# Starting a Mamba scan after one of four input blocks, with the others made as pieces beside the scan

## The chip, the cores and the metric

The kernel runs on one core of a Trainium2 chip. The metric is the device time of one execution in microseconds. Before the change the median of three runs is 771.96 us (771.34 to 772.03).

## What is computed

The reference is a small network of two layers on 16 images of 24 x 24 tokens with 32 channels (L = 576 tokens an image). Layer 0 is a convolutional mixer and a recurrent step over tokens; layer 1 is a bidirectional Mamba block and a mixture of eight experts. Each part adds to the residual x. The change concerns the Mamba block alone, which runs once over the tokens and once over the reversed tokens:

```python
xz = x @ in_w.T
xc, z = jnp.split(xz, 2, axis=-1)                    # 64 channels each
xc = silu(causal_conv4(xc) + conv_b)
dt, Bm, Cm = jnp.split(xc @ x_w.T, ...)              # 2, 16 and 16 columns
dt = softplus(dt @ dt_w.T + dt_b)
h[t] = exp(dt * A) * h[t-1] + dt * Bm * xc           # 16 states a channel
y = (sum over states of h * Cm + xc * D) * silu(z)
return y @ out_w.T
```

## The kernel before, in words

**Layout.** All 128 partitions of a Mamba tensor are 64 channels in two directions. An image has 16 states, and one state of one image is one *tile* of 128 x 576; there are 256 tiles, `n = 16 * image + state`. The four images whose index has the same value of `b // 4` form a *block*: XC (conv output) and GZ (gate) of a block are 128 x 2304.

**Head.** After the third layer norm (`ln_pe`, `ln_dve`, called with n = 3) GpSimd writes a reversed copy XNR of the normed input XN (line 567). TensorE then makes eight conv units and eight z units, two for each block (`conv_unit`, line 1235; `z_unit`, line 1250). A conv unit is 32 matmuls of 32 rows by 64 columns, four taps times four groups times two directions, over 288 columns into four PSUM banks; a z unit is 8 such matmuls. ScalarE takes each unit out with a SiLU (`conv_out`, line 684; `z_out`, line 688). The order is written out by hand in `STAGES` (line 327), which also puts in the rows of images 0 and 1: the step size matmul (`v_rows`), the B and C rows (`bc_rows`), and the splitting of these rows into three bf16 parts (`take_high`, `take_middle` on TensorE, with copies between them on VectorE, lines 933 to 943). The loop of the scan starts on TensorE when all units are out (lines 1290 to 1293).

**Scan.** For each tile: TensorE spreads the state's B row over the partitions into one of three pairs of PSUM banks (`spread_b`, lines 1302 and 1303), VectorE multiplies it by DTX (`inputs_on_dve`, line 952), ScalarE makes the decay exp(dt * A) (`decay`, line 734) into one of three buffers, VectorE scans (line 964) into one of 14 slots. For the tiles with state 3, 7, 11 and 15 GpSimd makes the input from a B row that a DMA has spread (line 584), the decay goes into the PSUM pair, and VectorE scans from there (line 959). GpSimd multiplies two states at a time by their C rows, which DMAs spread into five buffers (`weigh`, line 591). TensorE adds each weighted state into a fourth PSUM pair (`add_state`, by `pair_matmul`, line 196), and VectorE multiplies the finished image by the gate (`gate_image`, line 969). An image's step sizes and rows are made two images ahead, at state 6 (`V_AFTER`) and state 10 (`BC_AFTER`), through the same three PSUM pairs.

**What sets the order.** All engines run a loop over n, written by hand, with counting semaphores. `USERS` (line 282) lists who takes a PSUM pair, in order; each user gets the pair that is expected to be free first (`released`), and `wait_place` waits for its owner. A tile is `late` when its pair comes free so late that its product is made directly before its own scan and not a scan earlier; TensorE then issues its spread behind the additions of that step, otherwise ahead of them. TensorE runs two tiles ahead of the scan (`AHEAD`), GpSimd's inputs four (`POOL_AHEAD`). SP issues all loads and stores of rows (lines 512 to 544), GpSimd the step sizes of later images (`step_sizes`, line 569).

**After the scan** the output projection (line 1348), the last norm, the router and the experts follow (lines 1337 to 1413).

Of the kernel before, what the change touches and what calls it, by code (L numbers as in the profile page):

```python
# [7 lines left out]
L = H * W  # L8
HALF = L // 2
# [31 lines left out]
NT = L // 32 * J  # L41

# [25 lines left out]
def build_program(nc, x_in, main_in, front_in, rows_in, experts_in, toeplitz_in, out):  # L68
# [3 lines left out]
    with ctx:  # L72
# [23 lines left out]
        BIG = sb("big", [128, 4 * T2])  # L96
# [4 lines left out]
        def big(cols):  # L101
            v = BIG[:, pos[0]:pos[0] + cols]
            pos[0] += cols
            assert pos[0] <= 4 * T2
            return v
# [29 lines left out]
        DECAY = [big(L) for _ in range(3)]  # L135
# [3 lines left out]
        XNR = BIG[:, pos[0]:pos[0] + N]  # L139
        TMP = [big(L) for _ in range(2)]  # L140
        MORE = big(2 * L)
# [13 lines left out]
        SLOT_PAIR = ([RING[:, 2 * i * L:2 * (i + 1) * L] for i in range(4)] + [MORE] +  # L155
                     [XN[:, 2 * i * L:2 * (i + 1) * L] for i in range(2)])
# [14 lines left out]
        PREPARED = 2  # L171
# [55 lines left out]
        xcw_set, sel_set, turned = sem("xcw_set"), sem("sel_set"), sem("turned")  # L227
        conv_mm, xc_set, z_mm, z_set = sem("conv_mm"), sem("xc_set"), sem("z_mm"), sem("z_set")
# [8 lines left out]
                                                       sem("scanned"))  # L237
        weighted, y_added, gated_y = sem("weighted"), sem("y_added"), sem("gated_y")
# [43 lines left out]
        USERS = []  # L282
        for n in range(NTILES):
            if n // DS + PREPARED < B and n % DS == V_AFTER:
                USERS.append(("v", n // DS + PREPARED))
            if n // DS + PREPARED < B and n % DS == BC_AFTER:
                USERS.append(("bc", n // DS + PREPARED))
            USERS.append(("tile", n))

        def released(user):  # L290

            kind, i = user
            if kind == "tile":
                return i + 1
            return (i - PREPARED) * DS + (V_AFTER - 0.7 if kind == "v" else BC_AFTER + 2.0)

        HELD, PLACES, OWNER_AHEAD = [None] * 3, {}, {}
        for user in USERS:
            place = min(range(3), key=lambda p: -1 if HELD[p] is None else released(HELD[p]))
# [7 lines left out]
        def wait_place(engine, user):  # L307
# [4 lines left out]
            engine.wait_ge({"tile": scanned, "v": v_set, "bc": low_set}[kind], i + 1)  # L312
# [11 lines left out]
        def image(t, i):  # L324
            return t[:, i * L:(i + 1) * L]

        STAGES = [("conv", 0, 0), ("conv", 1, 1), ("conv", 2, 0), ("rows", 0, 1), ("conv", 3, 0), ("high", 0, None),
                  ("conv", 4, 0), ("middle", 0, None), ("step sizes", 0, None), ("conv", 5, 1), ("conv", 6, 0),
                  ("conv", 7, 1), ("z", 0, 0), ("rows", 1, 1), ("z", 1, 0), ("high", 1, None), ("z", 2, 0),
                  ("middle", 1, None), ("z", 3, 0), ("z", 4, 1), ("z", 5, 0), ("z", 6, 1), ("z", 7, 0)]  # L330
        QUADS = [(kind, i) for kind, i, q in STAGES if q is not None]
        QUAD_OF = {(kind, i): q for kind, i, q in STAGES if q is not None}

        def scratch(b):

            return TMP[b % 2] if b > 0 else SLOT[DS // 2 - 1]

        def wait_quad(engine, user):

            mine = [u for u in QUADS[:QUADS.index(user)] if QUAD_OF[u] == QUAD_OF[user]]  # L340
            if mine:
                kind, i = mine[-1]
                engine.wait_ge({"conv": xc_set, "z": z_set, "rows": low_set}[kind], i + 1)
# [157 lines left out]
        def _(sp):  # L501
# [8 lines left out]
            sp.dma_start(EWB, experts_in).then_inc(experts_loaded, 16)  # L510
# [22 lines left out]
            for b in range(PREPARED):  # L533
                store_rows(b)
            for n in range(-POOL_AHEAD, NTILES):
                m = n + POOL_AHEAD
                if m < NTILES and m % DS == 0:
# [1018 lines left out]
```

## Time and profile before

| | us |
|---|---|
| median of three runs | 771.96 |
| the profiled execution | 776.96 |
| its span, first to last instruction | 775.2 |
| busy: TensorE, VectorE, GpSimd, ScalarE | 637.2, 625.9, 470.1, 365.4 |

In the rows below PE is TensorE, PEld its weight loads, DVE VectorE, ACT ScalarE, POOL GpSimd, SP the engine that issues DMAs. A row of a timeline has the start in us from the span's start, the time from the start of the first to the end of the last of the instructions that it merges, the engine, the line, the operation, output and inputs by the program's names, the shapes, the count, and in brackets the idle time of the engine before it and what ended that. L964 is line 964.

### The profile page before, as it was taken

Reading aid. Unit: us, or ns where it says so; the run is one execution under the profiler, and the core shown is the slowest. Engines: PE = TensorE matmul, PEld = TensorE weight load, DVE = VectorE, ACT = ScalarE, POOL = GpSimd, SP = SyncE. Lnnn points to the kernel's source line nnn. Section 1 sums busy time; section 2 is a strip of 40 time slices with the busy share of each in tenths; the row PEclk is TensorE's granted clock in tenths of the full one; section 3 lists DMA queues with packets and bytes.
Section 4 is the critical chain, followed back from the end, with each engine's and each line's share of the span. In section 5 each row is a group of like instructions: output and inputs, shape, how many; then the busy total and the mean of one; then the engine's idle time right before and its main releaser. Section 6 shows DMA issues by size and latency. Waiting matters only on the chain. (4 is left out here: it accounts for less than half of the span.)

```text
span 775.2 us, 14062 instructions
## 1 busy us (share of the span) xinstructions
PE 637.2 (82%) x5592; PEld 399.8 (52%) x5598; DVE 625.9 (81%) x683; ACT 365.4 (47%) x583; POOL 470.1 (61%) x239
## 2 busy tenths in 40 slices
PE   7899779978749888888888888888888887796695
PEld 4787436645415545545545545545545544452242
DVE  4376974233169999999999999999999999978765
ACT  3222246653676556556556556556556554312000
POOL 2000000001129999999999999999999999960000
PEclk9999989987977999999999999999999999998677
DMA  8500000000079878987778888977977877800001
GB/s 352 250 3 3 1 2 1 1 2 2 9 186 219 213 200 202 221 205 203 225 201 204 223 201 200 227 200 202 225 201 204 222 204 191 224 3 1 1 18 47
DMA packets 35490, 110.44 MB, mean 142 GB/s; under 512 B 6816, under 2 KB 8992, under 8 KB 35040
## 3 DMA queue, kind: packets, MB, share of 16 engines
q1 hardware_dynamic: 35200, 108.71, 53.0%
q8 instruction: 44, 0.72, 0.4%
q0 software_dynamic: 224, 0.83, 0.3%
q14 instruction: 22, 0.18, 0.1%
HBM read 105.97 MB, written 3.54 MB: 141 GB/s over the span
## 5 line engine op out<-in xcount | busy, mean ns | idle before, releaser
L591 POOL TENSOR_TENSOR ring<-ring,big 128x1152 f32<-128x1152 f32 x74 | 193.8, 2632 | 7.9 <-DVE ring L964 7.9
L196 PE MATMUL banks<-ring,main_params 128*128 128x288 f32 x592 | 173.8, 422 | 0.6 <-POOL ring L591 0.6
L734 ACT ACTIVATE big<-big,small 128x576 f32<-128x576 f32 x192 | 142.5, 765 | 28.9 <-DVE ring L964 15.8
L952 DVE TENSOR_TENSOR banks<-banks,big 128x576 f32<-128x576 f32 x192 | 141.0, 741 | 8.3 <-PE banks L1303 8.3
L964 DVE TENSOR_TENSOR_SCAN ring<-big,banks 128x576 f32<-128x576 f32 x111 | 146.0, 1337 | 1.5
L1302 PE MATMUL banks<-big,selectors 96*128 96x512 bf16 x192 | 73.4, 393 | 63.3 <-DVE ring L964 32.9
L196 PEld LDWEIGHTS banks<-ring,main_params 128*128 128x128 f32 x592 | 105.2, 191 | 36.1 <-issue 4.0
L567 POOL COPY big<-normed 128x288 f32<-128x288 f32 x8 | 3.0, 430 | 175.1 <-DVE normed L493 175.1
L591 POOL TENSOR_TENSOR normed<-normed,big 128x1152 f32<-128x1152 f32 x36 | 94.5, 2632 | 0.6 <-DVE normed L964 0.5
L734 ACT ACTIVATE banks<-big,small 128x576 f32<-128x576 f32 x64 | 47.5, 742 | 77.4 <-DVE ring L964 44.4
L196 PE MATMUL banks<-normed,main_params 128*128 128x288 f32 x288 | 83.5, 420 | 0.0
L1302 PEld LDWEIGHTS banks<-big,selectors 96*128 96x128 bf16 x192 | 18.6, 97 | 111.9 <-DVE ring L964 52.3
L964 DVE TENSOR_TENSOR_SCAN normed<-big,banks 128x576 f32<-128x576 f32 x54 | 71.2, 1337 | 0.8
L584 POOL TENSOR_TENSOR ring<-big 128x576 f32<-128x576 f32 x37 | 52.2, 1410 | 14.3 <-DMA big<-bc_rows 14.3
L196 PE MATMUL banks<-big,main_params 128*128 128x288 f32 x208 | 59.6, 416 | 0.0
L196 PEld LDWEIGHTS banks<-normed,main_params 128*128 128x128 f32 x288 | 51.0, 190 | 16.7 <-issue 1.9
L1215 PE MATMUL banks<-big,main_params 128*128 128x90 f32 (+4 forms) x208 | 51.6, 368 | 0.1
L959 DVE TENSOR_TENSOR_SCAN ring<-banks,ring 128x576 f32<-128x576 f32 x37 | 49.6, 1340 | 0.0
L591 POOL TENSOR_TENSOR big<-big 128x1152 f32<-128x1152 f32 x18 | 47.3, 2630 | 0.3 <-DVE big L959 0.3
L398 PE MATMUL banks<-idle 128*128 128x128 bf16 (+1 forms) x154 | 40.9, 311 | 6.4 <-DVE big L1035 2.4
L639 ACT ACTIVATE big<-banks 128x90 f32<-128x90 f32 (+4 forms) x104 | 34.5, 332 | 19.1 <-PE banks L1215 12.8
L196 PEld LDWEIGHTS banks<-big,main_params 128*128 128x128 f32 x208 | 37.3, 190 | 12.0 <-issue 0.9
(192 smaller groups left out, 1005.6 us busy)
## 6 DMA issues: line engine op xcount, KB each, us to landing
big<-bc_rows SPq DMA_DIRECT2D x256, 288.0 KB, 4.4
big<-bc_rows SPq DMA_DIRECT2D x128, 144.0 KB, 4.5
big<-toeplitz_in SPq DMA_DIRECT2D x1, 3584.0 KB, 25.0
big<-toeplitz_in SPq DMA_DIRECT2D x1, 2560.0 KB, 15.6
bc_rows<-big SPq DMA_DIRECT2D x16, 144.0 KB, 3.6
big<-toeplitz_in SPq DMA_DIRECT2D x1, 1536.0 KB, 10.3
residual<-x_in SPq DMA_DIRECT2D x2, 576.0 KB, 5.8
out<-big SPq DMA_DIRECT2D x16, 72.0 KB, 1.8
```

What stands on the lines that cost most here:

```text
L196: last = nc.tensor.matmul(PS[rows, 2 * p + a, 0:HALF], lhsT, rhs[:, bass.ds(at + a * HALF, HALF)], start=start, stop=stop, skip_group_chec ...
L398: nc.tensor.matmul(PS[:, bank, 0:cols], IDLE[:, 0:128], IDLE[:, 0:cols], start=True, stop=True)
L567: nc.gpsimd.tensor_copy(there, XN[:, j * L + a * HALF:j * L + (a + 1) * HALF][:, ::-1]).then_inc(turned, 1)
L584: nc.gpsimd.tensor_tensor(SLOT[n % SLOTS], BT[m % 3], DTX[n // DS % 2], ALU.mult).then_inc(u_pool, 1)
L591: nc.gpsimd.tensor_tensor(slots, slots, CT[k % 5], ALU.mult).then_inc(weighted, 1)
L639: nc.scalar.activation(at_step(YP, k, 1, images_of(h)), step_place(k, h), ACT.Sigmoid).then_inc(rec_y[h], 1)
L734: nc.scalar.activation(out, DT[b % 3], ACT.Exp, scale=ANEG[:, s:s + 1]).then_inc(decay_set, 1)
L952: nc.vector.tensor_tensor(u, u, DTX[n // DS % 2], ALU.mult).then_inc(u_dve, 1)
L959: nc.vector.tensor_tensor_scan(slot, place, slot, 0.0, ALU.mult, ALU.add).then_inc(scanned, 1)
L964: nc.vector.tensor_tensor_scan(slot, DECAY[m % 3], place, 0.0, ALU.mult, ALU.add).then_inc(scanned, 1)
L1215: nc.tensor.matmul(step_place(k, h), par("vt"), at_step(YP, k, 0, images_of(h)), start=False, stop=True, skip_group_check=True).then_inc(r ...
L1302: nc.tensor.matmul(PS[:, 2 * place, :], lhsT, SPLIT[b % 4][:, 0:BANK], start=True, stop=True)
```

## The change

- Only block 0 (two z units, then two conv units) is made ahead of the scan. The conv units read XN backwards instead of the copy XNR, which is gone; GpSimd's copies too.
- The rows of image 0 alone are made ahead of the scan; softplus of image 0 reads PSUM, its step sizes are added and multiplied on VectorE and not on GpSimd.
- The other three blocks are made in 12 conv pieces and 12 z pieces of two PSUM banks (two groups, both directions), at the tiles in CONV_AT and Z_AT. A piece takes one of the three PSUM pairs. ScalarE copies it out at once without SiLU, and one SiLU of 2304 columns for a block follows later (XC_SILU_AT, Z_SILU_AT), with a table load before and after it.
- The rows of image 1 are made at tiles 4 and 11, those of image 2 at 15 and 18, later ones as before.
- ScalarE makes the decays of VectorE's tiles four tiles ahead of the scan, into five buffers; two of them and a scratch lie in the place of the expert weights, which are loaded after the scan. Decays of the two kinds of tiles count on different semaphores.
- Two slot pairs move out of XN, which must stay whole until the last piece.

```diff
-        DECAY = [big(L) for _ in range(3)]
+        DECAY = [big(L) for _ in range(3)] + [EWB[:, i * L:(i + 1) * L] for i in range(2)]
...
+        V_AT = [None, 4, 15] + [(b - 2) * DS + V_AFTER for b in range(3, B)]
+        BC_AT = [None, 11, 18] + [(b - 2) * DS + BC_AFTER for b in range(3, B)]
+        CONV_AT = [2, 8, 21, 24, 66, 72, 82, 88, 130, 136, 146, 152]
+        Z_AT = [34, 40, 50, 56, 98, 104, 114, 120, 162, 168, 178, 184]
+        XC_SILU_AT = {31: 1, 95: 2, 159: 3}
+        Z_SILU_AT = {79: 1, 143: 2, 207: 3}
...
+            if kind == "bc":
+                return BC_AT[i] + 2.0
+            return {"v": V_AT, "z": Z_AT, "conv": CONV_AT}[kind][i] - 0.7
...
# SP
-            sp.dma_start(EWB, experts_in).then_inc(experts_loaded, 16)
...
-            for b in range(PREPARED):
-                store_rows(b)
+            store_rows(0)
+            sp.wait_ge(rows_stored[0], 16)
             for n in range(-POOL_AHEAD, NTILES):
                 m = n + POOL_AHEAD
...
+                if n == 10:
+                    store_rows(1)
+                if n == 17:
+                    store_rows(2)
...
+            sp.wait_ge(scanned, NTILES)
+            sp.wait_ge(dt_set, B)
+            sp.dma_start(EWB, experts_in).then_inc(experts_loaded, 16)
# GpSimd
-            step_sizes(0)
+            pool.wait_ge(dtx_set, 1)
# ScalarE
+            def conv_piece_out(i, p):
+                j, a, h = piece(i)
+                act.wait_ge(conv_mm, 2 + i + 1)
+                nc.scalar.activation(four(XC, j, a)[:, 2 * h:2 * h + 2, :], pair(p), ACT.Identity,
+                                     bias=par("convb")).then_inc(xc_out, 1)
...
+            def late_silu(t, j, done):
+                nc.scalar.activation(whole(t, j), whole(t, j), ACT.Silu).then_inc(done, 1)
+                nc.scalar.preload_act_table_set("natural_log_exp_and_others")
...
+                for d in range(2 if m == 0 else 0):
+                    decay(d)
+                if m + 2 in DVE_TILES:
+                    decay(m + 2)
+                if m in POOL_TILES:
                     decay(m)
-                if m // DS + 1 < B and 4 <= m % DS < 8:
+                if m in Z_AT:
+                    z_piece_out(Z_AT.index(m), place_of(("z", Z_AT.index(m))))
+                if m in CONV_AT:
+                    conv_piece_out(CONV_AT.index(m), place_of(("conv", CONV_AT.index(m))))
...
# VectorE, image 0
+            dve.wait_ge(sp_set, 1)
+            dve.wait_ge(v_set, 1)
+            nc.vector.tensor_tensor(DT[0], DT[0], scratch(0), ALU.add).then_inc(dt_set, 1)
...
+            nc.vector.tensor_tensor(DTX[0], DT[0], image(XC, 0), ALU.mult).then_inc(dtx_set, 1)
# TensorE
+            def both_ways(c, j, start, stop):
+                forth = XN[c, j * L + start:j * L + stop]
+                back = XN[c, (j + 1) * L - stop:(j + 1) * L - start][:, ::-1]
+                return enumerate((forth, back))
+            def conv_taps(j, a, groups, bank):
+                for k in (3, 2, 1, 0):
                     first = max(a * HALF, DC - 1 - k)
+                    for g in groups:
+                        c = slice(C * g, C * (g + 1))
+                        for d, src in both_ways(c, j, first - (DC - 1) + k, (a + 1) * HALF - (DC - 1) + k):
+                            last = nc.tensor.matmul(PS[d * DI:(d + 1) * DI, bank + g - groups[0], first - a * HALF:HALF],
+                                                    XCW[c, k * DI:(k + 1) * DI], src,
+                                                    start=k == DC - 1, stop=k == 0)
...
+            pe.wait_ge(ln_out, 2 * 3 + 1)
+            z_taps(0, 0, ALL, 0, (0,))
+            pe.wait_ge(ln_out, 2 * 3 + 2)
+            z_taps(0, 0, ALL, 0, (1,)).then_inc(z_mm, 1)
+            z_taps(0, 1, ALL, 4, (0, 1)).then_inc(z_mm, 1)
+            pe.wait_ge(xcw_set, 1)
+            for a in range(2):
+                pe.wait_ge(z_out, a + 1)
+                conv_taps(0, a, ALL, 4 * a)
...
+                if m in CONV_AT:
+                    wait_place(pe, ("conv", CONV_AT.index(m)))
+                    conv_part(CONV_AT.index(m), place_of(("conv", CONV_AT.index(m))))
...
+                if m in Z_AT:
+                    wait_place(pe, ("z", Z_AT.index(m)))
+                    z_part(Z_AT.index(m), place_of(("z", Z_AT.index(m))))
                 if m in DVE_TILES and not late(m):
                     spread_b(m)
```

## Rows read from the trace of the kernel before

**Rows 1.** Busy time by stretch: us, PE, PEld, DVE, ACT, POOL, granted clock, DMA

```profile
427.00:456.00 29.00, 24.52 (x106) 15.58 (x106) 28.82 (x30) 16.84 (x26) 28.92 (x15) 1.00 0.80 209
...
182.00:184.00 2.00, 1.62 (x32) 1.13 (x40) 0.00 (x0) 0.00 (x0) 1.35 (x4) 0.59 0.00 0
```

**Rows 2.** Timeline of POOL: the first weighing and the last two

```profile
229.04 2.62 POOL L591 TENSOR_TENSOR ring<-ring,big 128x1152 f32<-128x1152 f32 x1 [7.13 <-DVE ring L964]
...
685.41 5.20 POOL L591 TENSOR_TENSOR ring<-ring,big 128x1152 f32<-128x1152 f32 x2 [0.39 <-DVE ring L964]
```

**Rows 3.** Timeline of DVE: third norm, start of the scan, last scan

```profile
178.91 2.62 DVE L493 TENSOR_TENSOR normed<-normed,banks 128x1152 f32<-128x1152 f32 x2 [0.78 <-PE banks L437]
...
224.37 1.43 DVE L952 TENSOR_TENSOR banks<-banks,big 128x576 f32<-128x576 f32 x2 [7.07 <-PE banks L1303]
...
240.50 0.77 DVE L952 TENSOR_TENSOR banks<-banks,big 128x576 f32<-128x576 f32 x1 [1.21 <-PE banks L1303]
...
686.50 1.33 DVE L959 TENSOR_TENSOR_SCAN ring<-banks,ring 128x576 f32<-128x576 f32 x1
```

**Rows 4.** Timeline of ACT between norm and scan

```profile
186.32 1.22 ACT L686 ACTIVATE big<-banks,main_params 128x1152 f32<-128x1152 f32 x1 [7.76 <-PE banks L1245]
...
188.26 1.22 ACT L686 ACTIVATE big<-banks,main_params 128x1152 f32<-128x1152 f32 x1 [0.72 <-PE banks L1245]
...
199.26 1.28 ACT L715 ACT_TABLE_LOAD   x1
...
200.55 0.68 ACT L699 ACTIVATE ring<-big 128x576 f32<-128x576 f32 x1
```

**Rows 5.** Timeline of PE between norm and scan

```profile
182.38 0.76 PE L1245 MATMUL banks<-normed,conv_weights 32*64 32x288 f32 x4 [2.94 <-POOL big L567]
...
190.01 1.24 PE L196 MATMUL banks<-big,w_dt 128*128 128x288 f32 x4
...
191.08 1.13 PE L196 MATMUL banks<-big,main_params 128*128 128x288 f32 x4
...
192.15 0.47 PE L1245 MATMUL banks<-normed,conv_weights 32*64 32x288 f32 x4
...
192.17 0.47 PE L1245 MATMUL banks<-big,conv_weights 32*64 32x288 f32 x4
...
194.27 0.43 PE L196 MATMUL banks<-big,neg_ident 96*64 96x288 bf16 x2
```

**Rows 6.** DMA issues, median us to landing

```profile
big<-bc_rows SPq DMA_DIRECT2D x256, 288.0 KB, 4.4
...
bc_rows<-big SPq DMA_DIRECT2D x16, 144.0 KB, 3.6
```

**Rows 7.** Timeline of PE in the middle of the scan

```profile
439.14 0.38 PE L1302 MATMUL banks<-big,selectors 96*128 96x512 bf16 x1
...
440.26 1.24 PE L196 MATMUL banks<-big 128*128 128x288 f32 x4 [0.71 <-DVE big L969]
...
441.34 1.13 PE L196 MATMUL banks<-ring,main_params 128*128 128x288 f32 x4
...
442.31 0.38 PE L1302 MATMUL banks<-big,selectors 96*128 96x512 bf16 x1
...
457.77 0.39 PE L1302 MATMUL banks<-big,selectors 96*128 96x512 bf16 x1 [0.38 <-DVE ring L959]
```

**Rows 8.** Timeline of DVE in the same stretch

```profile
441.39 0.74 DVE L952 TENSOR_TENSOR banks<-banks,big 128x576 f32<-128x576 f32 x1
...
446.46 0.74 DVE L952 TENSOR_TENSOR banks<-banks,big 128x576 f32<-128x576 f32 x1
...
447.29 1.35 DVE L964 TENSOR_TENSOR_SCAN normed<-big,banks 128x576 f32<-128x576 f32 x1
...
459.54 0.74 DVE L952 TENSOR_TENSOR banks<-banks,big 128x576 f32<-128x576 f32 x1
460.19 2.58 DVE L964 TENSOR_TENSOR_SCAN ring<-big,banks 128x576 f32<-128x576 f32 x2
```

More of the change, by code:

```diff
@@ L103, in big @@
             pos[0] += cols
-            assert pos[0] <= 4 * T2
+            assert pos[0] <= BIG_W
             return v
@@ L138, in build_program @@
         STAGE = [big(L)[64:128, :] for _ in range(3)]
-        XNR = BIG[:, pos[0]:pos[0] + N]
-        TMP = [big(L) for _ in range(2)]
-        MORE = big(2 * L)
+        TMP = [big(L), EWB[:, 2 * L:3 * L]]
+        MORE = [big(2 * L) for _ in range(3)]
         pos[0] = 0
@@ L281, in build_program @@
         DVE_TILES = [n for n in range(NTILES) if n % DS not in POOL_U]
[L282 to L288, printed above, removed]
+        V_AT = [None, 4, 15] + [(b - 2) * DS + V_AFTER for b in range(3, B)]
[4 more added lines that the diff above has]
+        Z_SILU_AT = {79: 1, 143: 2, 207: 3}
+        AT_TILE = {n: [("tile", n)] for n in range(NTILES)}
+        for b in range(1, B):
+            AT_TILE[V_AT[b]].insert(0, ("v", b))
+            AT_TILE[BC_AT[b]].insert(0, ("bc", b))
+        for i, n in enumerate(Z_AT):
+            AT_TILE[n].insert(0, ("z", i))
+        for i, n in enumerate(CONV_AT):
+            AT_TILE[n].insert(0, ("conv", i))
+        USERS = [user for n in range(NTILES) for user in AT_TILE[n]]
         def released(user):
@@ L311, in wait_place @@
             kind, i = OWNER_AHEAD[user]
-            engine.wait_ge({"tile": scanned, "v": v_set, "bc": low_set}[kind], i + 1)
+            if kind == "z":
+                engine.wait_ge(z_out, 2 + i + 1)
+            elif kind == "conv":
+                engine.wait_ge(xc_out, 2 + i + 1)
+            else:
+                engine.wait_ge({"tile": scanned, "v": v_set, "bc": low_set}[kind], i + 1)
+                if kind == "bc":
+                    engine.wait_ge(staged, i + 1)
         def late(n):
@@ L325, in image, with wait_xc, piece @@
             return t[:, i * L:(i + 1) * L]
[L327 to L332, printed above, removed]
-        def scratch(b):
[L336 to L343, printed above, removed]
+        def wait_xc(engine, b):
+            if b < GROUPS:
+                engine.wait_ge(xc_out, 2)
+            else:
+                engine.wait_ge(xc_silu, b // GROUPS)
+        def scratch(b):
+            return TMP[b % 2]
+        def piece(i):
+            return 1 + i // 4, i // 2 % 2, i % 2
         def first_chunk(k):
@@ L705, in softplus @@
                 else:
[L706 removed]
+                    act.wait_ge(sp_step, 3 * b + 2)
                     nc.scalar.activation(scratch(b), scratch(b), ACT.Ln, bias=1.0).then_inc(sp_set, 1)
[L709 to L720 removed]
+            z_unit_out(0, 0)
+            z_unit_out(1, 1)
+            conv_out(0, 0)
+            conv_out(1, 1)
+            nc.scalar.preload_act_table_set("natural_log_exp_and_others")
+            nc.scalar.activation(AEXP, par("alog"), ACT.Exp).then_inc(aexp_set, 1)
+            act.wait_ge(v_mm, 1)
+            nc.scalar.activation(img(scratch(0), 0), pair(0), ACT.Abs, bias=par("dtb")).then_inc(sp_step, 1)
+            act.wait_ge(sp_step, 1)
+            nc.scalar.activation(scratch(0), scratch(0), ACT.Exp, scale=-1.0).then_inc(sp_step, 1)
+            nc.scalar.activation(img(DT[0], 0), pair(0), ACT.Relu, bias=par("dtb")).then_inc(v_set, 1)
+            act.wait_ge(sp_step, 2)
+            nc.scalar.activation(scratch(0), scratch(0), ACT.Ln, bias=1.0).then_inc(sp_set, 1)
+            act.wait_ge(high_set, 1)
+            nc.scalar.activation(img(STAGE[0], 0, slice(0, 64)), pair(1, slice(64, 128)), ACT.Copy).then_inc(staged, 1)
             def decay(n):
@@ L1259, in v_rows, with z_part, conv_part @@
+            def z_part(i, p):
+                j, a, h = piece(i)
+                z_taps(j, a, (2 * h, 2 * h + 1), 2 * p, (0, 1)).then_inc(z_mm, 1)
+            def conv_part(i, p):
+                j, a, h = piece(i)
+                conv_taps(j, a, (2 * h, 2 * h + 1), 2 * p)
             def v_rows(b, p):
```

209 lines of the change are left out of this document (92 added, 117 removed).

## The prediction, on record before the result

> **What bounds the kernel now.** I read four views in this order: the busy time by stretch, to find the bound of the long scan stage; the two ends of that stage on GpSimd and VectorE; the order of work between the third layer norm and the first scan; and one image in the middle of the scan, TensorE beside VectorE. In the middle of the scan VectorE is busy for 28.82 us of 29, GpSimd for 28.92, TensorE for 24.52 and ScalarE for 16.84 [rows 1]. GpSimd weighs the first pair of states at 229.04 and ends at 690.61, and just before that it waits for VectorE again [rows 2]; VectorE makes its first product at 224.37 and ends its last scan at 687.83 [rows 3]. So two engines fill the scan, with GpSimd right behind VectorE at both ends, and neither has room to take back a delay: a wait of VectorE moves the end. Ahead of the scan VectorE does next to nothing: the norm ends at 181.53, the first product follows at 224.37 after a wait of 7.07 us [rows 3]. Those 43 us are TensorE and ScalarE making all four blocks. After the scan 84.6 us remain (775.2 less 690.6); the change leaves their order as it is.
>
> **The head, now one block.** The norm ends at 181.53 [rows 3]. The eight z matmuls of a half are a quarter of a conv unit, and a unit takes 1.94 us, the distance of two conv SiLUs that wait for TensorE [rows 4]; so z of the first half ends near 181.8 (its forward direction was made a half norm earlier), z of the second at 182.3. SiLU, at most 1.22 [rows 4]: 183.0. Conv 0 needs that SiLU and its banks: 184.9; conv 1: 186.9; its SiLU: 188.1. The step sizes' and B/C matmuls take 2.14 together (190.01 to 192.15 [rows 5]): 190.3. On ScalarE the table load (1.28) and four softplus steps (0.68 each) [rows 4] end at 192.3. VectorE copies (0.75; a product of that size took 0.77 [rows 3]) and TensorE subtracts (0.43 [rows 5]) by turns: 192.2. Then VectorE adds DT, copies the low part and makes DTX, three operations at 0.75: 194.5. A dozen hand-overs and small operations make it 195.3, against 224.37: the first product comes **29 us earlier**. 
>
> SP now waits for the landing of the first rows' store alone (staged near 193.5, 3.6 us later at 197.1) before any load; everything on SP is behind that wait. B of tile 3 and the first C then need 4.4 each, their issues close together [rows 6]: 201.5 and about 203. VectorE reaches tile 3 some 6 us after its first product, so B costs it 0.5 us (0 to 1.5). GpSimd starts weighing at 203 and has 461.6 us of work (229.04 to 690.61 [rows 2]): it can end at **664.6** at the earliest. Its step sizes of image 0 went to VectorE and are in the head's sum.
>
> **The pieces beside the scan.** A piece has half a unit's matmuls, but also half its array tiles at work (two groups in two directions, not four in two). If those run together as the eight do, a conv piece still takes 1.94 us; 0.97 is the lower end, 3.94 the upper, if the directions of one group come one after the other. I take 1.94, as the row is of the same matmuls, and 0.49 for a z piece. A change between the full array and 32x64 tiles costs about 0.10: 1.07 from the last full-array group to conv (191.08 to 192.15 [rows 5]) against 0.97 from one to the next (441.34 to 442.31 [rows 7]). So 2.14 a conv piece, 0.69 a z piece.
>
> By the Trainium skill, TensorEngine Tiling (Array Packing), Key Properties, a change of tiling mode drains the engine. The row agrees in kind, with 0.10 us; were the whole matmul group to end first (1.13 long, not 0.97), each change would be 0.16 and the sum 1.5 us longer.
>
> A piece stands in TensorE's queue ahead of the spread and the add of its tile, and takes one of three PSUM pairs, so the spread of that tile becomes a late one, behind the add. (By the diff's own rule there are 82 late tiles instead of 56.) VectorE then makes the product directly before its scan, and that pair costs 0.83 instead of 0.65 (446.46 to 447.29 against 459.54 to 460.19 [rows 8]): 0.18 each. Two positions occur in images 4, 5, 8, 9 (conv) and 2, 3, 6, 7, 10, 11 (z):
> - Tile 2. The pair comes free where the spread now runs, 457.77 [rows 7]. Conv to 459.9, an accumulation of about 1.05 (1.08 and 0.97 at 440.26 and 441.34 [rows 7]) to 460.95, the spread of 0.43 to 461.4. VectorE would make that product after the next scan (1.3), at 459.54 plus 1.3, 460.8 [rows 8]. It waits 0.6, plus 0.18: **0.8**. A z piece ends before 458.5, and only the 0.18 remains.
> - Tile 8. Conv runs from 439.14 to 441.2, the image's first two accumulations take 2.05 (440.26 to 442.31), the spread (0.38 and its short second matmul) 0.43 [rows 7]: 443.7. VectorE is ready at 441.39 plus 1.3, 442.7 [rows 8]. It waits **1.0**; with z, 0.1.
>
> Four images at 1.8 are 7.2 us, six at 0.3 are 1.8. Image 0: conv 0 fills TensorE before the first scans (0.7, with TensorE at 1.2 GHz there); B of tile 3, 0.5; conv 1 at 1.2 GHz takes 3.94, then 2.05 and 0.43, in all 6.4 after scan 5, while VectorE has two scans, 2.6: 3.8. Its present wait of 1.21 at 240.50 [rows 3] goes. Together 3.8. Image 1: conv 2 gets its pair only when the last copy of image 2's rows is out, about as scan 19 ends; 2.14, 1.05 and 0.43 stand against a product and a scan (1.95): 1.65. The step sizes behind it, 0.4; conv 3 as at tile 8, 1.0; three late tiles, 0.5. Together 3.6. All pieces: **16.4 us** of VectorE.
>
> **What is hidden.** ScalarE gains 24 small copies (about 0.7 each) and six SiLUs of 2304 columns with two table loads: about 2.4 and 2 x 1.28, 5 us [rows 4]. The decays now stand four tiles ahead, 4 x 1.81 (28.9 over 16) or 7.2 us, so this is covered; without that cover every SiLU would hold VectorE. More decay buffers alone gain nothing: VectorE waits for no decay now. The expert weights' load moves on SP's queue from the start to behind the last scan, where only the output stores follow it; the output projection, the last norm and the router stand between and cover it; uncovered, it would cost what of its landing lies past the router. On the same queue the stores of the rows of images 1 and 2 now stand among the C loads (five buffers, so each load leads by up to ten tiles) and hold up none in time.
>
> **Sum.** 29 earlier, 16.4 given back: 12.6. The scan ends on VectorE at 675.2 and on GpSimd 2.8 later, above its 664.6, so VectorE holds the end. 776.96 (span 775.2) becomes 764.4 in the profiled execution; the runs' median stands 5.0 below it: 771.96 becomes **759.4 us**.
>
> **Rivals.**
> - The pieces are hidden: TensorE has 4.5 us idle an image against 4.3 for two conv pieces, and GpSimd's late start lends VectorE some lead. Then GpSimd's 664.6 decides, 26 us gained: 746. Against it, the idle time lies behind the spreads that the pieces push back. 0.20.
> - The head stays at 1.2 GHz: 24 earlier, 764.4. For: gaps between z, SiLU and conv; against: none near 2.94 us. 0.07.
> - TensorE becomes the bound in conv images (24.5 plus 4.3 of 28.9) and its backlog doubles the waits, 16.4 more: 776 at worst, 771 as the likeliest, about no change. 0.06.
> - **Slower:** the two directions of one group, now issued next to each other (before, four groups of one direction came first), don't run together. A conv piece is 3.94, twelve times 2.0 more on VectorE: 783. It decides from 3.05 us a piece on (12.6 over 12, plus 2.0). Against: both directions (normed and its reversed copy in big) start 0.02 us apart now [rows 5]. 0.07.
> - ScalarE's SiLUs aren't covered: six times 5 us, 789. 0.03.
>
> My forecast has 0.57. Within 0.2% (1.5 us) is about what a measurement can tell from no change. Faster: 0.57, 0.20, 0.07 and a third of the 0.06, 0.86; slower 0.11; same 0.03. The range runs from the hidden case, 745, over the forecast's own (751 to 768, from the bounds of the head and of the piece) to 769; it leaves out the slower cases and some of the backlog.
>
> **What would show it.** The first product near 195; the first weighing near 203; conv pieces of 1.9 to 2.1 us; waits of VectorE for the spread at tiles 2 and 8 of conv images and a few us in images 0 and 1, none for decays; GpSimd idle some 10 us. A first product after 200, pieces over 3 us, or GpSimd without idle time would prove me wrong.

## The result, and the profile after

The changed kernel's median is 768.78 us (765.87 to 771.95, 6 runs) against 772.0 for the kernel before beside it, ratio 0.994 (0.9917 to 0.9964); in a second set of runs it is 767.94 (10 runs), ratio 0.9916 (0.9886 to 0.9947). So it is 0.6 to 0.8% faster. The forecast was 759.4: the sign held, the time lies at the upper edge of the range, and more than half of the gain did not arrive. Runs of one kernel lie some us apart, and the longer ones have the lower mean granted clock of TensorE (762.4 us at 0.96, 770.7 at 0.946).

Two traces of each kernel, by stage (us, from the timeline of VectorE; the last column is the span):

| kernel | norm ends | first product | last scan ends | span |
|---|---|---|---|---|
| before, the trace shown ahead | 181.53 | 224.37 | 687.83 | 775.2 |
| before, second trace | 180.65 | 222.40 | 685.57 | 772.6 |
| changed | 181.74 | 195.78 | 679.37 | 766.5 |
| changed, second trace | 180.87 | 194.91 | 678.42 | 765.5 |

From the norm to the first product the time fell from 42.8 to 14.0 us, or by the second pair from 41.75 to 14.0. From the first product to the last scan it rose from 463.5 to 483.6: 20.1 us given back (20.3 by the second pair), where the forecast has 16.4. Behind the last scan there are 87.4 and 87.0 before, 87.1 and 87.1 after.

VectorE of the changed kernel (its timeline; "x2" is two instructions in a row, the bracket the idle time ahead of them and what ended it):

```profile
179.12 2.62 DVE L509 TENSOR_TENSOR normed<-normed,banks 128x1152 f32<-128x1152 f32 x2 [0.48 <-PE banks L453]
...
195.78 1.43 DVE L1007 TENSOR_TENSOR banks<-banks,big 128x576 f32<-128x576 f32 x2
...
200.39 0.77 DVE L1007 TENSOR_TENSOR banks<-banks,big 128x576 f32<-128x576 f32 x1 [0.68 <-PE banks L1364]
...
216.74 1.43 DVE L1007 TENSOR_TENSOR banks<-banks,big 128x576 f32<-128x576 f32 x2 [5.91 <-PE banks L1364]
...
242.50 0.77 DVE L1007 TENSOR_TENSOR banks<-banks,big 128x576 f32<-128x576 f32 x1 [1.83 <-PE banks L1364]
...
245.82 0.76 DVE L1028 TENSOR_TENSOR big<-big,banks 128x576 f32<-128x576 f32 x1 [0.28 <-PE banks L194]
...
250.31 1.43 DVE L1007 TENSOR_TENSOR banks<-banks,big 128x576 f32<-128x576 f32 x2 [1.22 <-PE banks L1364]
...
276.29 0.74 DVE L1028 TENSOR_TENSOR big<-big,banks 128x576 f32<-128x576 f32 x1
...
327.64 0.77 DVE L1007 TENSOR_TENSOR banks<-banks,big 128x576 f32<-128x576 f32 x1 [0.51 <-PE banks L1364]
...
339.83 1.43 DVE L1007 TENSOR_TENSOR banks<-banks,big 128x576 f32<-128x576 f32 x2 [1.10 <-PE banks L1364]
...
678.03 1.34 DVE L1014 TENSOR_TENSOR_SCAN ring<-banks,ring 128x576 f32<-128x576 f32 x1
```

These answer to [rows 3]. The wait of 7.07 us ahead of the first product is gone. In its place VectorE waits for a spread (L1364) behind each conv piece: 0.68 at tile 2 and 5.91 at tile 8 of image 0, 1.83 and 1.22 in image 1, and 0.51 with 1.10 in images 4, 5, 8 and 9 (one image stands for the four). No wait is for a decay. The wait of 1.21 us of before stood at the point where the 5.91 stands now, between scans 7 and 8 of image 0, and has gone into it (without any piece there 1.84 remain, as a run below shows).

TensorE in image 0 (timeline), then its windows (busy time, granted clock as a share of 2.4 GHz, DMA share, GB/s):

```profile
195.66 4.10 PE L1302 MATMUL banks<-normed,conv_weights 32*64 32x288 f32 x32
...
208.40 4.10 PE L1302 MATMUL banks<-normed,conv_weights 32*64 32x288 f32 x32 [4.06 <-DVE ring L1020]
212.42 2.29 PE L194 MATMUL banks<-big 128*128 128x288 f32 x4
214.50 1.95 PE L194 MATMUL banks<-ring,main_params 128*128 128x288 f32 x4
216.29 0.38 PE L1363 MATMUL banks<-big,selectors 96*128 96x512 bf16 x1
...
238.88 2.17 PE L1302 MATMUL banks<-normed,conv_weights 32*64 32x288 f32 x32 [0.73 <-ACT big L699]
240.98 1.24 PE L194 MATMUL banks<-big,main_params 128*128 128x288 f32 x4
```

```profile
204.00:208.00 4.00, 0.34 (x2) 0.74 1.04 233
208.00:212.00 4.00, 3.60 (x32) 0.50 1.02 225
212.00:216.00 4.00, 4.00 (x15) 0.50 1.05 236
```

TensorE stands idle for 4.06 us until scan 5 frees a pair of banks (L1020), and then has piece 1, the D product (xc times D) and the first accumulation in a row, all at 1.2 GHz: 4.10, 2.29 and 1.95 us. The spread for which VectorE waits comes behind all three, at 216.29. The same kind of piece at 2.4 GHz, at 238.88, takes 2.10 to the next matmul.

GpSimd (timeline), answering to [rows 2]:

```profile
203.56 2.63 POOL L608 TENSOR_TENSOR ring<-ring,big 128x1152 f32<-128x1152 f32 x1 [1.44 <-DMA big<-bc_rows]
...
676.96 5.19 POOL L608 TENSOR_TENSOR ring<-ring,big 128x1152 f32<-128x1152 f32 x2 [0.41 <-DVE ring L1020]
```

It weighs from 203.56 to 682.15, 478.6 us for what took 461.6 before [rows 2], so it now waits some 17 us longer, where the forecast has some 10. It ends 2.8 us behind VectorE as before: VectorE still sets the end.

**Where the 20.1 us lie.** The gate product (L1028, before L969) stands once an image. Before, two of them are 28.94 us apart in every image up to the last few:

```profile
265.81 0.74 DVE L969 TENSOR_TENSOR big<-big,banks 128x576 f32<-128x576 f32 x1
...
294.75 0.74 DVE L969 TENSOR_TENSOR big<-big,banks 128x576 f32<-128x576 f32 x1
```

After, the first five distances are 30.47, 29.29, 29.90, 30.98 and 30.35, then 29.29, 29.90, 30.98, 30.36, 29.28 and 29.09, then 28.94 where no piece is left. Up to the first gate 8.6 us are lost (50.04 from the first product, against 41.44), 1.5 in the next distance, 10.0 in all the others. So images 0 and 1 cost about 10.1 us, and images 2 to 11 about 10.0.

### The profile page after: what moved, and what is told of

The parts are those of the page before. It is cut to its first block and busy times, and to the rows that moved or that the text cites. A ratio compares the mean times of both kernels' runs of the same rounds, so it can differ in the third digit from the quotient of the medians.

```text
span 766.5 us, 14111 instructions
## 1 busy us (share of the span) xinstructions
PE 656.9 (86%) x5598; PEld 404.1 (53%) x5598; DVE 625.5 (82%) x678; ACT 393.1 (51%) x617; POOL 465.5 (61%) x229
## 5 line engine op out<-in xcount | busy, mean ns | idle before, releaser
L1007 DVE TENSOR_TENSOR banks<-banks,big 128x576 f32<-128x576 f32 x192 | 140.8, 746 | 16.5 <-PE banks L1364 16.1
L608 POOL TENSOR_TENSOR big<-big 128x1152 f32<-128x1152 f32 x54 | 141.7, 2632 | 5.2 <-DVE big L1020 4.6
L194 PE MATMUL banks<-big,main_params 128*128 128x288 f32 x496 | 143.0, 420 | 0.5 <-DVE ring L1014 0.3
L194 PEld LDWEIGHTS banks<-big,main_params 128*128 128x128 f32 x496 | 87.9, 190 | 31.5 <-issue 5.2
L773 ACT ACTIVATE big<-big,small 128x576 f32<-128x576 f32 x116 | 87.7, 764 | 9.6 <-DVE ring L1020 4.3
L1020 DVE TENSOR_TENSOR_SCAN ring<-big,banks 128x576 f32<-128x576 f32 x67 | 88.8, 1342 | 1.6
L1020 DVE TENSOR_TENSOR_SCAN big<-big,banks 128x576 f32<-128x576 f32 x49 | 64.9, 1343 | 0.8
L773 ACT ACTIVATE experts<-big,small 128x576 f32<-128x576 f32 x76 | 57.6, 763 | 5.3 <-DVE ring L1020 3.2
L1020 DVE TENSOR_TENSOR_SCAN ring<-experts,banks 128x576 f32<-128x576 f32 x44 | 58.6, 1342 | 0.7
L1020 DVE TENSOR_TENSOR_SCAN big<-experts,banks 128x576 f32<-128x576 f32 x32 | 42.7, 1341 | 0.7
L1302 PE MATMUL banks<-normed,conv_weights 32*64 32x288 f32 (+3 forms) x512 | 34.0, 441 | 7.2 <-DVE ring L1020 4.1
```

Of the source, the lines that this page charges most:

```text
L194: last = nc.tensor.matmul(PS[rows, 2 * p + a, 0:HALF], lhsT, rhs[:, bass.ds(at + a * HALF, HALF)], start=start, stop=stop, skip_group_chec ...
L608: nc.gpsimd.tensor_tensor(slots, slots, CT[k % 5], ALU.mult).then_inc(weighted, 1)
L773: nc.scalar.activation(out, DT[b % 3], ACT.Exp, scale=ANEG[:, s:s + 1]).then_inc(done, 1)
L1007: nc.vector.tensor_tensor(u, u, DTX[n // DS % 2], ALU.mult).then_inc(u_dve, 1)
L1020: nc.vector.tensor_tensor_scan(slot, DECAY[m % len(DECAY)], place, 0.0, ALU.mult, ALU.add).then_inc(scanned, 1)
L1302: last = nc.tensor.matmul(PS[d * DI:(d + 1) * DI, bank + g - groups[0], first - a * HALF:HALF], XCW[c, k * DI:(k + 1) * DI], src, start=k ...
```

## The experiments

**One tap of four** (leaves out three taps of the conv of blocks 1 to 3, so that the trace has 8 matmul records for a piece instead of 32):

```
-            def conv_taps(j, a, groups, bank):
+            def conv_taps(j, a, groups, bank, taps=(3, 2, 1, 0)):
...
-                conv_taps(j, a, (2 * h, 2 * h + 1), 2 * p)
+                conv_taps(j, a, (2 * h, 2 * h + 1), 2 * p, (3,))
```

> The changed kernel with one of four taps in the 12 conv pieces (the blocks 1 to 3 of the convolution lack three taps): the pieces keep their PSUM pairs, places in the queues and copies, but TensorE needs about 0.5 us instead of 2.1. Theory (the piece's time ahead of the spread in TensorE's queue): the waits of 0.51 and 1.10 us at tiles 2 and 8 of images 4, 5, 8 and 9 go, those of images 0 and 1 shrink to 2 or 3 us in all; some 10 us less, about 758. Rival (the piece's hold on the pair, or the copy on ScalarE): waits change by less than a third, and the time by under 4 us.

Measured: 754.29 us (751.5 to 755.84), ratio 0.9746 (0.9702 to 0.9789). The waits at tiles 2 and 8 of images 4, 5, 8 and 9 are gone; in image 0 3.16 of the 5.91 us remain, as the chain of D and accumulation still runs at 1.2 GHz (timelines of TensorE and VectorE):

```profile
208.18 1.24 PE L1302 MATMUL banks<-normed,conv_weights 32*64 32x288 f32 x8 [3.82 <-DVE ring L1020]
209.35 2.29 PE L194 MATMUL banks<-big 128*128 128x288 f32 x4
211.43 2.13 PE L194 MATMUL banks<-ring,main_params 128*128 128x288 f32 x4
```

```profile
213.90 1.43 DVE L1007 TENSOR_TENSOR banks<-banks,big 128x576 f32<-128x576 f32 x2 [3.16 <-PE banks L1364]
```

The scan stage is 471.1 us, 7.7 above before's. The waits account for some 3 of that; the rest stays although the pieces have a quarter of their matmuls, and is about what 26 more late tiles cost at the 0.18 us of [rows 8] (4.7). The gate products show it without any wait: the first ten distances are 29.28 or 29.29 us, 0.34 or 0.35 above before's 28.94, and each takes in two late tiles.

```profile
270.82 0.74 DVE L1028 TENSOR_TENSOR big<-big,banks 128x576 f32<-128x576 f32 x1
...
300.10 0.75 DVE L1028 TENSOR_TENSOR big<-big,banks 128x576 f32<-128x576 f32 x1
```

So the length of the pieces causes their waits at tiles 2 and 8, and their places cost 0.18 each beside.

**Idle matmuls in TensorE's pauses up to piece 1** (and the same edit again, with more runs):

```
+            pe.wait_ge(xc_out, 1)
+            keep_warm(4, bank=3)
...
+            keep_warm(2, bank=6)
...
+                keep_warm({5: 3, 6: 3, 7: 10}.get(m, 0), bank=6)
```

> The changed kernel with matmuls on an idle tile in TensorE's pauses from the step sizes' matmuls to conv piece 1 (tile 8). Theory (the granted clock): conv pieces 0 and 1 take about 2.1 us instead of 4.1, the first accumulations 1.1 instead of 2.3, and VectorE's waits of 0.68 and 5.91 us in image 0 become at most 0.2 and about 1.5 to 2; 4 to 5 us less in all, about 764. Rival (the PSUM pair, or GpSimd's late B rows, sets these waits): pieces get shorter, but the waits stay and the time is within 1 us of the changed kernel.

> The kernel with matmuls on idle data in TensorE's pauses up to conv piece 1, unedited, in more rounds, as its first look had four runs. Theory (the idle matmuls hold TensorE at 2.4 GHz for piece 1 and image 1's pieces): 762 to 765 us again, and the wait at tile 8 of image 0 near 3.0. Rival (that the clock held was chance): 766 to 769 us, with the wait near 5.3 in its trace and the granted clock under 0.8 at 208 to 216.

Measured: 763.86 us (4 runs), ratio 0.9877 (0.9841 to 0.9913); again 765.46 (761.83 to 767.76, 6 runs), ratio 0.9904 (0.9874 to 0.9934). Timelines of the first:

```profile
205.04 3.42 PE L414 MATMUL banks<-idle 128*128 128x512 bf16 x10
208.38 2.16 PE L1302 MATMUL banks<-normed,conv_weights 32*64 32x288 f32 x32
```

```profile
212.97 1.43 DVE L1007 TENSOR_TENSOR banks<-banks,big 128x576 f32<-128x576 f32 x2 [3.00 <-PE banks L1369]
```

At 2.4 GHz piece 1 takes 2.16 us and the wait is 3.00 instead of 5.91. That is the clock's share of it in one trace. This traced run has a span 6.9 us shorter than the changed kernel's: 3.0 of that lie in the scan stage (480.6 us), and 3.1 behind the scan (84.04 us), where the kernel is the same. In the second trace the clock did not hold (windows of TensorE), and the wait was 4.96:

```profile
204.00:208.00 4.00, 2.50 (x29) 1.00 1.05 236
208.00:212.00 4.00, 4.00 (x18) 0.50 1.03 235
```

The idle matmuls had ended 1.5 us ahead of the piece there, and TensorE fell to 1.2 GHz within it. So the rival is right for that trace, though not for the median: the idle matmuls held the clock in one of two traces. Whether they help the median stays open, as the interval of the second set overlaps that of the changed kernel's (0.9886 to 0.9947).

**The conv pieces behind image 1, one to each of images 2 to 9 at tile 2, not two to each of images 4, 5, 8 and 9:**

```
-        CONV_AT = [2, 8, 21, 24, 66, 72, 82, 88, 130, 136, 146, 152]
+        CONV_AT = [2, 8, 21, 24, 34, 50, 66, 82, 98, 114, 130, 146]
```

(and the z pieces at tile 8 of images 2 to 12, with one more at tile 14 of image 2).

> The changed kernel with eight conv pieces all at tile 2 of images 2 to 9, and the z pieces at tile 8 (one at tile 14). Theory: a conv piece at tile 2 costs VectorE 0.51 plus 0.18, at tile 8 1.10, so four pieces moved from 8 to 2 give back 4 times 0.6, and z pieces at 8 cost 0.1 to 0.2 each: 2 to 3 us less, about 766. Rival (TensorE's load as a whole, not the place, costs the time): no change within 1 us.

Measured: 770.81 us (762.44 to 772.98, 10 runs), ratio 0.9947 (0.9916 to 0.9979). The waits did what was expected (eight of 0.51 and 0.52, none of 1.10; the scan stage 481.9, 1.7 less), the median did not. The trace is of the run of 762.44 us; the runs near the median have none, so what they lose by comparison isn't shown. With the idle matmuls added:

> The matmuls on idle data in TensorE's pauses up to conv piece 1 of image 0, and the pieces spread over the images so that no image has a second one at tile 8. Theory (two separate terms): the wait of image 0 falls from 5.9 to 3.0 and the four waits of 1.10 become waits of 0.51, so 4.9 from the one (763.9) and 2.4 from the other, less some clock: 760 to 763 us. Rival (the gains of both come from the same thing, TensorE's granted clock as a whole): no faster than the one with the idle matmuls alone, 763.9, within 1 us.

Measured: 767.57 us (762.58 to 769.06, 6 runs), ratio 0.9895 (0.9854 to 0.9936): no sum of two gains. Of the four pieces' waits none is of 1.10 here either, but the idle matmuls did not hold the clock (0.72 at 208 to 212), and image 0 has its wait (VectorE's timeline):

```profile
216.47 1.43 DVE L1007 TENSOR_TENSOR banks<-banks,big 128x576 f32<-128x576 f32 x2 [5.33 <-PE banks L1369]
```

**Idle matmuls behind the scan** (`keep_warm` of 16, 12 and 18 between the router's steps instead of 10, 8 and 6):

> The changed kernel with 22 more matmuls on idle data between the router's steps (16, 12 and 18 instead of 10, 8 and 6), nothing else. Theory (behind the scan TensorE falls to the 1.2 GHz level because it idles 4.7 us ahead of the first expert product): the granted clock of the expert products rises from 0.5 to 0.85 or more, the stretch from the last scan to the end goes from 87 to about 84 us, and the run is 2.5 to 4 us faster (764.5 to 766). Rival (the tail hangs on VectorE's and ScalarE's routing, the clock goes with it by chance): the tail stays within 1 us of 87 and the run within 1 us of 768.8. If the added matmuls get in the way of the router's own: 1 to 3 us slower.

Measured: 768.79 us (10 runs), ratio 0.9942 (0.9919 to 0.9966), no change. From the last scan to the end it took 87.4 us. The gain did not come: TensorE's granted clock was 0.78 at 716 to 720 and 0.50 from 720 to 732, the same slow expert products with 3.34 us of idle time ahead of them instead of 4.65. As an idle time is left, this doesn't show whether it is what lowers the clock. This trace also shows image 1 with another clock (the window of TensorE, and VectorE's timeline):

```profile
240.00:248.00 8.00, 8.00 (x36) 0.57 1.03 228
```

```profile
244.54 0.77 DVE L1007 TENSOR_TENSOR banks<-banks,big 128x576 f32<-128x576 f32 x1 [3.75 <-PE banks L1364]
...
248.22 0.77 DVE L1007 TENSOR_TENSOR banks<-banks,big 128x576 f32<-128x576 f32 x1 [1.47 <-PE banks L1364]
```

In the trace of the changed kernel that window has 1.00 and the waits are 1.83 and under 0.25. A stretch at 1.2 GHz that begins within a piece of image 1 costs 3.4 us, with the kernel unchanged there.

**Decays two tiles ahead in three buffers, as before:**

```
-        DECAY = [big(L) for _ in range(3)] + [EWB[:, i * L:(i + 1) * L] for i in range(2)]
+        DECAY = [big(L) for _ in range(3)]
...
-                for d in range(2 if m == 0 else 0):
-                    decay(d)
-                if m + 2 in DVE_TILES:
-                    decay(m + 2)
-                if m in POOL_TILES:
+                if m < NTILES:
                     decay(m)
```

> The changed kernel with its decays two tiles ahead in three buffers, as they were, in place of four tiles ahead in five. Theory (the forecast's: the lead covers the six SiLUs of 2304 columns with their table loads, about 5 us each): VectorE waits for decays at the six SiLUs. A lead of two tiles is 3.6 us, so 0.5 to 1.5 us each, 3 to 9 in all: 772 to 778 us. Rival (ScalarE has room enough anyway, as it is busy 16.8 of 29 us): no wait for a decay, within 1.5 us of the changed kernel, 768.8.

Measured: 765.68 us (761.98 to 768.28, 4 runs), ratio 0.9897 (0.9846 to 0.9948): not slower. ScalarE's and VectorE's timelines at the first late SiLU:

```profile
260.25 1.28 ACT L724 ACT_TABLE_LOAD   x1
261.54 2.12 ACT L724 ACTIVATE big<-big 128x2304 f32<-128x2304 f32 x1
263.69 1.28 ACT L725 ACT_TABLE_LOAD   x1
264.98 2.11 ACT L773 ACTIVATE big<-big,small 128x576 f32<-128x576 f32 x3
```

```profile
265.10 0.74 DVE L1003 TENSOR_TENSOR banks<-banks,big 128x576 f32<-128x576 f32 x1
265.79 2.60 DVE L1016 TENSOR_TENSOR_SCAN ring<-big,banks 128x576 f32<-128x576 f32 x2
```

The SiLU and its two loads hold ScalarE from 260.25 to 264.98, 4.73 us, and the first decay behind them is out at about 265.7 (a third of 2.11 us), as the scan begins at 265.79 without a wait. The lead of two tiles just covers it; the other two tiles are not needed. No wait for a decay stands at the other five SiLUs either.

The scan stage is 483.7 us, as in the changed kernel, but behind the scan this run takes 82.2 us instead of 87.1. The instructions there are the same, with the same 4.65 us of idle time ahead of the first expert product; TensorE's granted clock is not. Windows of TensorE, first the changed kernel, then this one:

```profile
720.00:728.00 8.00, 8.00 (x133) 0.50 0.01 2
```

```profile
720.00:728.00 8.00, 7.22 (x144) 0.93 0.01 2
```

**The first four pieces later,** alone and together with the pieces behind image 1 moved as above:

```
-        CONV_AT = [2, 8, 21, 24, 66, 72, 82, 88, 130, 136, 146, 152]
+        CONV_AT = [13, 20, 24, 29, 66, 72, 82, 88, 130, 136, 146, 152]
```

> The first four conv pieces stand at tiles 13, 20, 24 and 29 instead of 2, 8, 21 and 24, nothing else is changed. Theory (conv pieces 0 and 1 cost so much because they stand where TensorE has just idled and its granted clock is at the 1.2 GHz level): the waits of VectorE in image 0 (0.68 and 5.9) fall under 1.5 us together, the clock at 208 to 216 may stay 0.5, the four pieces cost 0.5 to 1.9 us each where they now stand, and the run is 3 to 5 us faster than the changed kernel: 763 to 765.5 us. Rival (image 0 is slow whatever stands there, for instance by the rows' loads and TensorE's late start of the additions): the wait at tiles 7 to 9 of image 0 stays over 3 us, 767 to 770 us.

> The same four pieces moved, and the others one to an image at tile 2 instead of two (tiles 2 and 8) in every second image. Theory: the two terms add, 3 to 5 us from image 0 and about 2.3 us from four waits of 1.10 that become waits of 0.51: 760 to 763 us, with VectorE's waits for the spread under 10 us in all. Rival (what is saved on VectorE is lost to GpSimd, which then ends last): GpSimd is without idle time over 0.5 us after the first image, and the run is no faster than the one with the four pieces moved alone, within 1 us.

Measured: 766.81 us (6 runs), ratio 0.9924 (0.99 to 0.9948), and 768.59 (12 runs), ratio 0.9936 (0.9911 to 0.9962). VectorE's timeline of the first:

```profile
213.01 0.77 DVE L1007 TENSOR_TENSOR banks<-banks,big 128x576 f32<-128x576 f32 x1 [1.84 <-PE banks L1364]
...
223.09 0.77 DVE L1007 TENSOR_TENSOR banks<-banks,big 128x576 f32<-128x576 f32 x1 [1.55 <-PE banks L1364]
...
239.74 0.77 DVE L1007 TENSOR_TENSOR banks<-banks,big 128x576 f32<-128x576 f32 x1 [3.90 <-PE banks L1364]
...
260.37 1.43 DVE L1007 TENSOR_TENSOR banks<-banks,big 128x576 f32<-128x576 f32 x2 [1.58 <-PE banks L1364]
```

The theory failed in its sum. Without a piece tile 8 of image 0 waits 1.84 us instead of 5.91, as it should; but the pieces cost 1.55, 3.90, 1.22 and 1.58 where they went, beside the step sizes and rows of images 1 to 3, and again a piece fell into a low-clock stretch (granted clock 0.66 at 235 to 240). All waits for spreads come to 16.8 us, against 16.1, and the scan stage is 484.5, 0.9 more. In the second kernel's trace these waits come to 14.2 us, not under 10 as expected. It isn't enough to leave image 0; the piece must stand where TensorE has nothing to do.

**Piece 1 in the accumulator's banks.** The pair that gathers y is not used before the first accumulation of image 0. Made there, piece 1 need not wait for scan 5, and the 4.06 us of idle time ahead of it can hold it; the first accumulation waits for ScalarE's copy:

```
+        PLACES["conv", 1], OWNER_AHEAD["conv", 1] = Y_PAIR, None
...
+                    if b == 0:
+                        pe.wait_ge(xc_out, 4)
```

(and piece 1 is left out of the list that shares out the three pairs, so the spread of tile 8 also comes ahead of the D product again, and the wait is for that of tile 9). In a second kernel also the pieces behind image 1 are moved as above.

> Conv piece 1 is made in the accumulator's own pair of banks, which nothing uses before the first accumulation of image 0, so it needs no pair to come free and starts behind the spread of tile 7 (near 204) instead of at 208.4; the first accumulation waits until ScalarE has copied it out. Theory (piece 1 costs what it does because TensorE idles 4 us for its pair, falls to the 1.2 GHz level and then has piece, D and first accumulation in a row): piece 1 runs in that idle time even at 4.1 us, VectorE's wait at tile 8 of image 0 falls from 5.9 to between 1.5 and 3.0 us, and the run is 3 to 4.5 us faster than the changed kernel: 763.5 to 765.5 us. Rival (the time goes to the queue behind it in image 1, as it did where the pieces were moved to later tiles): VectorE's waits of images 0 and 1 together stay within 1.5 us of 9.9, and the run within 1.5 us of 768.

> Conv piece 1 in the accumulator's pair of banks, and the pieces behind image 1 one to an image at tile 2. Theory (two terms on VectorE's path): 3 to 4.5 us from image 0 and 2.3 us from the four waits of 1.10, 761 to 763.5 us. Rival (the lower clock takes it back, as it did with the pieces moved and nothing else): no faster than with piece 1 alone in the accumulator's banks, within 1 us.

Measured: 761.33 us (761.01 to 764.31, 6 runs), ratio 0.9849 (0.9823 to 0.9875); with the moved pieces 762.32 (758.54 to 764.44, 6 runs), ratio 0.9843 (0.9813 to 0.9872). Both beat both kernels; between the two there is no difference that these runs can tell, though the scan stage of the second is 478.9 us, 1.6 less. Timelines of TensorE and VectorE of the first:

```profile
204.23 4.10 PE L1305 MATMUL banks<-normed,conv_weights 32*64 32x288 f32 x32
...
209.19 2.29 PE L194 MATMUL banks<-big 128*128 128x288 f32 x4 [0.27 <-ACT big L715]
211.27 2.12 PE L194 MATMUL banks<-ring,main_params 128*128 128x288 f32 x4
```

```profile
213.91 0.77 DVE L1010 TENSOR_TENSOR banks<-banks,big 128x576 f32<-128x576 f32 x1 [2.69 <-PE banks L1367]
```

The piece still takes 4.10 us at 1.2 GHz, but it ends about where it began before, and the wait is 2.69. The scan stage is 480.5 us, 3.1 less than the changed kernel's, with all other images as they were. Four runs each take one part out of the 5.91 us: a shorter piece leaves 3.16, the higher clock 3.00, the piece in other banks 2.69, no piece at all 1.84. So image 0's cost came not from the piece's length alone, but from piece, D and accumulation in a row behind a wait for banks, at the lower clock. The kernel gained more than 3.1, 5 to 7 us by the ratios; what the rest is, the traced run (764.31, the longest of its six) does not show.

**The kernel before, traced again:**

> The kernel of before, unchanged, for a second trace. Theory: the first trace, at 776.96 us, holds about 5 us that its other runs (771.3 to 772.5) don't, so a second trace ends nearer 772, and the stage in which it is shorter than the first is where the missing gain of the medians lies; I expect that stage to be one in which TensorE stood at its lower clock (head or first image of the scan). Rival: the profile adds 5 us to any execution of this kernel; then the second trace is 777 again and stage by stage the same.

Measured: 773.31 us (770.63 to 776.8, 10 runs), ratio 0.9995 (0.997 to 1.002). Its traced run took 774.4. It had the first conv unit of the head at 2.4 GHz (granted clock 1.00 at 182 to 184, where [rows 1] have 0.59), and its head was 1.1 us shorter. Of the 2.6 us between the two spans another 0.9 lie ahead of the end of the norm. The rival falls, as tracing does not add a fixed 5 us; but the second trace is not near 772 either, so where the other runs are shorter still is not shown.

**The changed kernel, traced again:**

> The changed kernel unedited, for a second trace of it. Theory (TensorE's granted clock sets how much of the gain arrives): 765 to 771 us; the waits of VectorE stand as in the first trace (5.9 in image 0, 1.8 in image 1, 0.51 and 1.10 in the four conv images, each within 0.1), head about 14.0 and scan 483.6 from the first product to the last scan; what differs between two traces of it is the stretch from the last scan to the end, 84 us where TensorE's granted clock is over 0.8 between 690 and 770, 87 where it is about 0.7. Rival (the first trace was an odd one): the wait in image 0 or the scan differs by over 2 us.

Its waits agree with the first trace (16.1 and 15.8 us in all; 5.53 in image 0), and so do its stages (the table above). The rival, an odd first trace, falls.

## Why the prediction missed most of the gain

- **The head, 29 us: right.** First product 195.78 (forecast 195.3), 28.8 us earlier against the trace read ahead, 27.7 by the second pair of traces. It ran at 2.4 GHz, as taken. Two deviations cancel in part: the rows' matmuls ended near 191.6 (forecast 190.3), and from there to the first product it took 4.2 us (forecast 5.0). Reading XN backwards, put at nothing, costs little: the two conv units take 4.13 us together, against twice 1.94. The first weighing came at 203.56 (forecast 203), behind 1.44 us of waiting for its rows. The 0.5 us for B of tile 3 did not occur: VectorE has no wait there.
- **A piece's time: right.** 2.10 us at 2.4 GHz (forecast 2.14 with its mode changes). By the Trainium skill, TensorEngine Tiling (Array Packing), Key Properties, a change of tiling mode drains the engine. The row is in keeping with that: a piece with its two changes takes 0.16 us more than the 1.94 of the unit.
- **Tiles 2 and 8 of conv images: right.** 0.51 and 1.10 us against 0.6 and 1.0; the waits of the four images come to 6.5 (forecast 6.4).
- **The late tiles: mis-sized.** I charged 0.18 us at tile 2 only and 0.1 for a z piece at tile 8. Both positions of all ten images pay 0.18, as the gate products of the kernel with one tap show: images 2 to 11 cost 10.0 us against 9.0, of which 6.5 are waits and 3.5 are 20 late tiles. The prediction counts the 26 further late tiles and has their price, but charges only part of them.
- **Image 0: the step that failed.** The wait at tile 8 was put at 3.8 us: the conv at 1.2 GHz (3.94), and behind it the two accumulations at 2.05 and the spread at 0.43. The conv was right (4.10). The accumulations were taken from rows of the middle of the scan, at 2.4 GHz; here they ran at 1.2 GHz too, 3.87 us from 212.42 to 216.29 instead of 2.05, and the wait was 5.91. With image 1 (waits 3.3 against 3.05) and late tiles and hand-overs of 1.4 where I had 0.5, the first two images cost 10.1 against 7.4.
- These two terms make 3.7, and 16.4 becomes 20.1. By traced runs the changed kernel should have taken 764.4 us and took 768.34; 3.7 of these 3.9 us are shown above.
- **The step to the median: failed, and is the larger part.** I took the 5.0 us by which the traced run stood above the median of before as a constant of tracing, to be subtracted from the changed kernel too. It isn't one: the changed kernel's traced runs stand 0.4 and 0.6 below its medians, and before's second one 1.1 above. Some of the first run's excess lay in the head that the change takes out (1.1 us of conv at the lower clock), and so was counted as gain. Against medians the gain is 3.2 and 5.7 us; by traced runs 8.6 and 7.1. Which stretches the other runs lose can't be said, as they have no trace. The traces show three places where TensorE's granted clock varies: image 0, image 1 (3.4 us), and the stage behind the scan. Of the fifteen traces here, eight take 86.9 to 87.5 us behind the scan and seven 82.2 to 86.0; 4.9 us separate two of them with the same instructions there, as much as the constant itself.
- **The rivals.** GpSimd's floor of 664.6 was not reached, nor did TensorE become the bound: where no piece stands the image keeps its 28.94 us. The directions run together (2.10, not 3.94). The uncovered SiLUs were no danger, and not for the reason given: the four-tile lead isn't what covers them, as two tiles do.

## What to carry to other kernels

Work that is fitted into pauses has to start in the pause: if it must first wait for a buffer that the busy engine frees, the pause passes empty and the work lands on the path, and a buffer that has no use yet at that point (here the accumulator's banks) was worth more than any other place that was tried. Price a stage's start from rows of that start, not from the steady middle, for everything that stands in the same queue behind the moved work. Take one trace's distance from the median as unknown, not as a constant, until a second trace shows where it lies.

## What was not expected of the hardware

TensorE's granted clock fell in stretches where it had hardly paused. Ahead of piece 2 of image 1 it idled 0.73 us in three traces: in the changed kernel's 240 to 248 ran at 1.00, with more idle matmuls behind the scan at 0.57, with idle matmuls and moved pieces at 0.62 from 240 to 242. Behind the scan it stayed at 0.50 for over 10 us whether 4.65 or 3.34 us of idle time stood ahead of it, and behind the same 4.65 us it came to 0.93 at 720 to 728 in one trace and 0.50 in another. Ten idle matmuls ahead of piece 1 held it in one trace and not in two others. By the Trainium skill, TensorE: Matmul & The Clock Gate, What's actually happening, the clock follows how busy the engine has been of late, and the number of slow matmuls at a start varies from run to run. The traces show such a variation in the middle of a run too, with image 1's waits at 1.83 or at 3.75 and 1.47 us for the same instructions.
